# A graph transformer layer on one core: scores and attention products in three blocks a group instead of seven

### What is the reference?

```python
nx = _layernorm(x, ln1_g, ln1_b)
q = (nx @ Wq + bq).reshape(B, S, HEADS, HEAD_DIM)      # k and v likewise
scores = jnp.einsum('bqhd,bkhd->bhqk', q, k) / np.sqrt(HEAD_DIM)
scores = jnp.where(adj_mask[:, None, :, :], scores, NEG)
attn = jax.nn.softmax(scores, axis=-1)
out = jnp.einsum('bhqk,bkhd->bqhd', attn, v).reshape(B, S, H)
x = x + (out @ Wo + bo)
nx = _layernorm(x, ln2_g, ln2_b)
return x + (jax.nn.gelu(nx @ W1 + b1, approximate=False) @ W2 + b2)
```

### What was edited?

`ORDER` is written anew, and with it the orders of ScalarE, VectorE and GpSimd in their `body`. No instruction is added, removed or altered. `LAST_ORDER`, group 15 and the MLP stage are as they were. In the old order scores and attention products of a group stand in seven places: S0, S1, S2 with O0, S3, O1, O2, O3. In the new one they stand in three: S0 with S1, then S2, S3, O0 and O1 in a row, then O2 with O3. The order of U and of W among themselves is kept.

```diff
-ORDER = [("S", 0), ("U", 0), ("U", 1), ("S", 1), ("U", 2), ("P", 0), ("U", 3), ("S", 2), ("O", 0), ("U", 4),
-         ("P", 1), ("U", 5), ("S", 3), ("W", 0), ("U", 6), ("O", 1), ("P", 2), ("U", 7), ("W", 1), ("O", 2),
-         ("U", 8), ("P", 3), ("U", 9), ("W", 2), ("O", 3), ("U", 10), ("U", 11), ("W", 3)]
+ORDER = [("S", 0), ("S", 1), ("U", 0), ("U", 1), ("U", 2), ("U", 3), ("P", 0), ("U", 4), ("P", 1), ("U", 5),
+         ("S", 2), ("S", 3), ("O", 0), ("O", 1), ("U", 6), ("U", 7), ("W", 0), ("U", 8), ("W", 1), ("P", 2),
+         ("U", 9), ("P", 3), ("U", 10), ("O", 2), ("O", 3), ("U", 11), ("W", 2), ("W", 3)]
...
                 fill_neg(g, 2)
+                fill_neg(g, 3)
                 if "N" in kinds_of(g):
                     rstd_of(g + 2)
-                fill_neg(g, 3)
...
+                exponent(g, 0)
                 unit(0)
-                exponent(g, 0)
+                exponent(g, 1)
                 unit(1)
-                exponent(g, 1)
+                unit(3)
                 take_probT(g, 0)
-                unit(3)
-                exponent(g, 2)
-                att_hi(g, 0)
                 unit(4)
                 take_probT(g, 1)
+                att_hi(g, 0)
+                exponent(g, 2)
+                att_hi(g, 1)
                 exponent(g, 3)
                 unit(6)
-                att_hi(g, 1)
+                unit(7)
                 take_probT(g, 2)
-                unit(7)
+                unit(9)
+                take_probT(g, 3)
+                unit(10)
                 att_hi(g, 2)
-                take_probT(g, 3)
-                unit(9)
                 att_hi(g, 3)
-                unit(10)
```

More of the change, by code:

```diff
@@ L803, in body @@
                 mask_and_shift(g, par, 0)
+                mask_and_shift(g, par, 1)
                 if ln:
@@ L807, in body @@
                 normalise(g, 0)
-                mask_and_shift(g, par, 1)
-                unit_v(0)
                 if ln:
@@ L814, in body @@
                 normalise(g, 1)
+                unit_v(0)
+                if ln:
+                    for t in range(TILES):
+                        ln_norm(g + 2, par, t)
+                    ln_transpose(g + 2, par, 0, 4)
+                unit_v(1)
+                if ln:
+                    ln_transpose(g + 2, par, 4, 6)
                 mask_and_shift(g, par, 2)
+                mask_and_shift(g, par, 3)
                 att_lo(g, 0)
[L817 to L820, removed]
+                att_lo(g, 1)
                 normalise(g, 2)
[L822 to L827, removed]
                 normalise(g, 3)
                 if ln:
[L830 to L834, removed]
+                    ln_transpose(g + 2, par, 6, 9)
+                residual(g, 0)
                 unit_v(2)
                 if ln:
-                    ln_transpose(g + 2, par, 5, 12)
-                residual(g, 2)
+                    ln_transpose(g + 2, par, 9, 11)
+                residual(g, 1)
+                if ln:
+                    ln_transpose(g + 2, par, 11, 16)
+                att_lo(g, 2)
                 att_lo(g, 3)
-                if ln:
-                    ln_transpose(g + 2, par, 12, 16)
                 unit_v(3)
@@ L845, in body @@
                         nx_lo(g + 2, k)
+                residual(g, 2)
                 residual(g, 3)
```

### Where does the old version spend its time?

The page is one execution under the profiler, slowest core; times in us unless marked ns, Lnnn a source line. Parts: engine busy times, 40 slices in busy tenths (PEclk is TensorE's granted clock), DMA queues, the critical chain, the costliest instruction groups (busy, mean ns, idle before and its releaser), DMA issues.

```text
span 2325.1 us, 30593 instructions
## 1 busy us (share of the span) xinstructions
PE 2288.6 (98%) x11568; PEld 1865.9 (80%) x11568; DVE 1200.6 (52%) x1975; ACT 792.8 (34%) x1298; POOL 291.7 (13%) x253
## 2 busy tenths in 40 slices
PE   6999999999999999999999999999999999999999
PEld 5787878788787877888888888888888888888887
DVE  5777777777777766434334334334334334334331
ACT  3444444444444444432222222222222222222222
POOL 3111111111111112620110110100100100100100
PEclk9999999999999999999999999999999999999999
DMA  4111121111111113311010010010010010010000
GB/s 137 51 56 56 60 70 66 55 55 55 55 55 60 41 47 104 127 37 37 1 37 26 11 37 23 15 37 21 16 37 20 18 37 19 19 37 19 19 19 19
DMA packets 67313, 99.29 MB, mean 43 GB/s; under 512 B 17680, under 2 KB 21776, under 8 KB 67216
## 3 DMA queue, kind: packets, MB, share of 16 engines
q1 hardware_dynamic: 61696, 97.27, 12.5%
q10 hardware_dynamic: 5520, 0.55, 0.2%
HBM read 64.25 MB, written 33.55 MB: 42 GB/s over the span
## 4 chain that ended last, share of the span: by engine, by line
PE 96%; DVE 2%; issue 1%; DMA 1%; ACT 0%; POOL 0%; SPq 0%; ACTq 0%; DVEq 0%
PE lin L154 11%; PE ps_out L154 10%; PE ps_out L156 10%; PE ps_out L155 10%; PE ps_h L155 10%; PE ps_h L154 10%; PE ps_h L156 10%; PE lin L155 10%; PE lin L156 10%; PE ps_scores L1042 3%; PE lin L1064 3%; PE ps_probT L1052 1%; DVE nxT_hi L746 1%; DMA raw<-in_L_gnn_W 0%; DMA x<-in_x 0%
## 5 line engine op out<-in xcount | busy, mean ns | idle before, releaser
L928 DVE TENSOR_TENSOR hT_lo<-hT,hT_hi 128x512 fp32r<-128x512 f32 x256 | 181.4, 709 | 856.8 <-ACT hT_hi L648 856.8
L638 ACT ACTIVATE hT<-ps_h,b_cols 128x512 f32<-128x512 f32 x256 | 176.6, 690 | 978.6 <-PE ps_h L156 978.6
L155 PE MATMUL ps_h<-mlp_nxT_lo,w_hi 128*128 128x512 f32 x1024 | 399.6, 390 | 4.9 <-issue 4.9
L154 PE MATMUL ps_h<-mlp_nxT_hi,w_lo 128*128 128x512 f32 x1024 | 399.1, 390 | 0.1
L154 PE MATMUL ps_out<-w_hi,hT_lo 128*128 128x512 f32 x1024 | 398.9, 390 | 0.3 <-POOL w_lo L453 0.3
L156 PE MATMUL ps_h<-mlp_nxT_hi,w_hi 128*128 128x512 f32 x1024 | 398.8, 389 | 0.0
L156 PE MATMUL ps_out<-w_hi,hT_hi 128*128 128x512 f32 x1024 | 398.8, 389 | 0.0
L155 PE MATMUL ps_out<-w_lo,hT_hi 128*128 128x512 f32 x1024 | 398.7, 389 | 0.0
L155 PEld LDWEIGHTS ps_h<-mlp_nxT_lo,w_hi 128*128 128x128 f32 x1024 | 192.2, 188 | 46.9 <-issue 7.4
L154 PEld LDWEIGHTS ps_h<-mlp_nxT_hi,w_lo 128*128 128x128 f32 x1024 | 192.1, 188 | 40.9 <-issue 1.0
L154 PEld LDWEIGHTS ps_out<-w_hi,hT_lo 128*128 128x128 f32 x1024 | 192.3, 188 | 40.4 <-issue 0.7
(11 more groups left out here) (90 smaller groups left out, 3223.8 us busy)
## 6 DMA issues: line engine op xcount, KB each, us to landing
xres<-in_x SPq DMA_DIRECT2D x64, 256.0 KB, 2.8
x_scratch<-xres SPq DMA_DIRECT2D x64, 256.0 KB, 2.0
x<-x_scratch SPq DMA_DIRECT2D x16, 1024.0 KB, 5.6
out<-x SPq DMA_DIRECT2D x64, 256.0 KB, 2.3
x<-in_x SPq DMA_DIRECT2D x15, 1024.0 KB, 5.9
raw<-in_L_gnn_W SPq DMA_DIRECT2D x16, 512.0 KB, 3.4
x<-in_x SPq DMA_DIRECT2D x4, 256.0 KB, 4.2
qT<-in_L_gnn_Wq SPq DMA_DIRECT2D x1, 1024.0 KB, 7.9
```

Of the source, the lines that this page charges most:

```text
L154: pe.matmul(out, lhs[1], rhs[0], start=first, stop=False)
L155: pe.matmul(out, lhs[0], rhs[1], start=False, stop=False)
L638: act.activation(hT[:, m % 2], ps_h[m % 2][:, :], ACT.Gelu, bias=b1_cols[:, m:m + 1]).then_inc(gelu_done, 1)
L928: dve.tensor_tensor(hT_lo[:, m % HR], hT[:, m % 2], hT_hi[:, m % HR].bitcast(F32), ALU.subtract).then_inc(h_split, 1)
```

### What were the times without the change?

| | us |
|---|---|
| median of 3 runs | 2328.38 |
| lowest and highest run | 2325.96, 2328.45 |
| the profiled execution, first to last instruction | 2325.1 |
| TensorE busy | 2288.6 (98%) |
| VectorE busy | 1200.6 (52%) |
| ScalarE busy | 792.8 (34%) |
| GpSimd busy | 291.7 (13%) |

### Faster or slower?

Run time went down by 0.93%.

| | before | after |
|---|---|---|
| median of the runs taken together, us | 2327.17 (4 runs) | 2305.95 (4 runs) |
| lowest and highest | 2325.74, 2328.45 | 2305.49, 2306.21 |
| the profiled execution, first to last instruction | 2325.1 | 2303.7 |
| TensorE busy | 2288.6 | 2266.8 |
| VectorE, ScalarE busy | 1200.6, 792.8 | 1198.4, 785.0 |

The ratio is 0.9907, 95% interval 0.9893 to 0.9921: 21.2 us faster, where 21.8 were predicted (2306.6). TensorE sheds 21.8 us of busy time with the same products: its products start closer together. On TensorE the changed kernel's lines are two lower (scores L1040, transposes L1050, attention products L1062).

A forecast was written before the change was run, and what follows sets the result against it. TensorE's own order was taken as the bound; 19.0 us from plain groups, 2.3 from group 0 and 0.5 from group 14 make 21.8, and 2325.1 - 21.8 + 3.3 = 2306.6 us, range 2302 to 2312.

The forecast's parts named there:

- The bound: Attention stage: TensorE, busy 55.00 of 55.00 us in a plain group, sets the pace; only its order or new waits matter.
- The price of a block: TensorE's small products: a lone tile costs 1.25 us, a block's further member 0.87; 0.38 is paid for entering and leaving.
- Plain groups: Groups 1 to 13: small products cost 9.90 us against 11.36, so 1.46 less each, 19.0 in all.
- the lone tile of transposes: A lone tile of probability transposes on TensorE was priced at 0.45 us, four of them in each new group.
- Groups 0 and 14: The two groups that are touched but not plain: 2.3 us gained in group 0, 0.5 in group 14.
- group 0's wait: In group 0's first unit, 1.75 us of waiting for VectorE's nxT_lo; S1's 0.87 was to fit into it.
- Group 14's new wait at W2: Without unit 11, W2 waits 1.0 us for att_lo: some 3.2 us of chain against 2.2 of TensorE work.
- The boundary inside a block: Between two tiles in a block: 0.06 us beyond 0.81 for streaming 16 records, making 0.87.
- free boundaries: Rival: boundaries between tiles inside a block cost nothing, 3.6 us less, making 2303 us; chance 0.08.
- The covers: TensorE work hiding other engines' chains in plain groups: 2.1 us at W0, 1.8 at W2, so no new waits.
- the hold by GpSimd that I feared: Rival: GpSimd holds VectorE, eating cover; 0.4 us a group makes 2312, all its early work about 2326; chance 0.10.
- The clock: Rival: lower clock behind each long block costs 27.8 us, making 2334; chance 0.06, shared with another costly new wait.

The follow-up runs named there:

- two-block kernel: The changed kernel with the next group's S0 and S1 moved right behind O2 and O3, two blocks a group: 2302.12 us, ratio 0.9884 to the kernel before.
- one more block: The changed kernel with unit 6 put between the scores and the attention products of the long block: 2313.74 us, ratio 0.9936 to the kernel before.
- S1 alone: The kernel before with only S1 moved up behind S0, all other engines' orders as before: 2323.99 us, ratio 0.9981.
- TensorE's order alone: The new ORDER on TensorE, other engines' orders as in the kernel before but for one VectorE step: 2670.34 us, ratio 1.147.

### Why was the prediction right?

**The bound.** TensorE's order alone set the time of a group, and still does: no wait between 100 and 815 us, busy 53.52 of 53.52. The two-block kernel is the second sign of it.

**The price of a block.** 0.87 for each further member, 0.38 once for the way in and out: the long block 3.87 (3.86 predicted), the pairs 2.12 (2.12), one more block +0.37, one less -0.37, S1 alone -0.35. That is the step on which nearly all of the 21.8 us rested.

**Plain groups.** 1.41 instead of 1.46, so the sum had 0.6 us too much in 13 groups. What was mis-sized is the lone tile of transposes: I closed its window six products behind it, at 0.45, where twelve products show 0.47 to 0.48 (above). The new order has four lone P where the old had three and one behind O1, so about half of the 0.05 lies there; the rest is within the rounding of the rows, whose prices are added ten times.

**Groups 0 and 14.** 2.25 against 2.3, and 0.60 against 0.5. S1 fits into group 0's wait as said. At its last quarter unit 0 still waits, 0.37 us for VectorE's `nx_lo`. Group 14's new wait at W2 is 1.02, predicted 1.0. Outside the groups the 0.65 behind group 15's first scores and the 0.5 ahead of the first ones nearly cancel, which is luck.

**The boundary inside a block: right value, wrong split.** I took the streaming of 16 records as 0.81 and called the other 0.06 the price of a boundary. By the Trainium skill (TensorEngine Tiling (Array Packing), Key Properties) a change of the tile within a mode does not drain the engine, and I held my reading of the row against it. That was a misreading. Two narrow stretches of TensorE's timeline in the kernel before settle it, one at the boundary of the very pair (410.35 to 410.40) and one at its end (411.395 to 411.405); the count is that of the records which touch the stretch:

```profile
410.14 0.39 PE L1042 MATMUL ps_scores<-kT,qT 128*64 128x128 f32 x4
410.36 0.28 PE L1064 MATMUL lin<-probT,v 128*64 128x128 f32 x2
...
411.13 0.28 PE L1064 MATMUL lin<-probT,v 128*64 128x128 f32 x2
```

The records start in pairs, two within 0.01 us. The last two pairs of scores start from 410.14 on and the first pair of attention products at 410.36: 0.11 from pair to pair, and no more across the boundary. Eight pairs are 0.88, the 0.87 of the sum within the reading. In the long block of the changed kernel the pairs start at 139.16, 139.27, 139.38 and 139.49, from the scores of one tile to those of the next, in the same step. The boundary costs nothing that shows, which agrees with the rule, and the streaming is the whole of the 0.87. The 0.81 came from spreading the 16 records evenly: from the first start (410.36) to the last pair's (411.13) are 0.77 us, and that is seven steps of a pair, of which a tile has eight, and not fifteen steps of a record, of which it would have sixteen. The modelled end that I used made only 0.01 of it (0.76). The rival "free boundaries", 2303 us, priced something that is not there; had I trusted it, I would have missed by 3 us. The trace of the kernel before had these rows, and they would have closed that rival.

**The covers.** They held. W0 starts at 147.78, and the low part that it waits for begins at 145.03 and takes some 0.7: about 2.1 us of cover, as walked. For W2 the first low part begins at 164.57 and W2 some 2.6 later, so 1.9, predicted 1.8. VectorE's rows ahead of W0, and GpSimd's beside them:

```profile
127.44 1.28 DVE L709 BATCH_NORM_STATS2 stats<-x 128x6 f32<-128x512 f32 x2
...
129.28 1.60 DVE L717 TENSOR_SCALAR var_eps<-moments 128x4 f32<-128x4 f32 x1
129.87 1.01 DVE L775 TENSOR_REDUCE row_sum<-softmax 128x8 f32<-128x512 f32 x1
...
138.67 0.69 DVE L753 TENSOR_TENSOR v<-lin,bv_all 128x512 f32<-128x512 f32 x1 [1.40 <-PE lin L156]
...
145.03 1.28 DVE L788 TENSOR_TENSOR attT_lo<-lin,attT_hi 128x512 fp32r<-128x512 f32 x2
...
164.57 1.29 DVE L788 TENSOR_TENSOR attT_lo<-lin,attT_hi 128x512 fp32r<-128x512 f32 x2 [4.12 <-ACT attT_hi L561]
```
```profile
127.38 2.55 POOL L421 TENSOR_TENSOR xres<-xres,bo_all 128x512 f32<-128x512 f32 x2 [16.91 <-DMA xres<-in_x]
129.86 1.00 POOL L417 MEMSET softmax<- 128x512 f32 x2
```

VectorE idles 1.40 ahead of unit 5's v where I had 2.4. Two of its operations are long here, `var_eps` with 1.60 and a sum over rows with 1.01 instead of 0.67, and both end at 130.88, where GpSimd's two fills end (130.86). Not every operation beside GpSimd is longer: the statistics that begin at 127.44 beside the biases take 1.28, as in the earlier trace rows. So the hold by GpSimd that I feared is there by the times, about a microsecond, here beside its fills and not, as in the earlier trace rows, beside a bias, and all of it fell into VectorE's idle time. No run took GpSimd's work away, so the cause is argued. That rival was small by cover and not by absence.

**The clock.** It stayed at 1.00 through the long block. Behind a stand of 4.67 us it was lower (TensorE's order alone, above). So small products do not cost it here, and standing still can. Not each stand does: behind one of 3.38 us for `zn` the kernel before shows 0.53 (910.61 to 914.20) and the changed kernel, behind the like one, 1.00 (889.93 to 896.00).

### What carries over to other kernels?

Where TensorE is busy without a break, look for the steps at which its products start further apart, and price them by starts over a whole unit of products, never by modelled lengths. Here each change between 128-column and 64-column products costs, in and out together, 0.38 us, and tiles of the narrow kind in a row pay it once; small products that keep all columns pay next to nothing. And move the other engines' orders with TensorE's: the same order without them was 15% slower than the kernel before, since waits come back, with a lower clock behind some of them.

### What did the runs show of the hardware that I had not expected?

- The records of 32-bit products with 128 columns start one by one, 0.11 us apart, scores and transposes alike. With 64 columns they start in pairs, 0.11 us from pair to pair. That a pair is one record of each half, so that the two halves run side by side, is my reading; the rows don't name the half. So the 64 columns halve the time of a tile's 16 records, 0.88 against 1.78, and the change of columns gives 0.38 of it back once a block.
- The Trainium skill says that TensorE's ends in the profile are computed and not seen (Perfetto Trace Analysis, Tensor Engine Instruction). Here that made only 0.01 of my error, 0.76 by the end against 0.77 by the starts; the 0.06 of the boundary came from records that start in pairs and were counted one by one.
- Behind one wait of 4.67 us the lower clock made products start 0.43 us apart and not 0.23. A wait can therefore cost more than its length, and the estimate of 9 us a group, made of lengths alone, was short for that reason as well.
